# Graph attention with residual and LayerNorm: unit splits ahead of the join in a batch's last tile

**Trace summary.** One profiled execution on the slowest core, in us unless ns is written; L12 is line 12 of the kernel. 1 busy time (PEld: TensorE's weight loads), 2 busy tenths in 40 slices (PEclk: granted clock), 3 DMA queues, 4 the chain that ended last, 5 costly groups with the idle time before them and its releaser, 6 DMA issues.

```text
span 1897.7 us, 27357 instructions
## 1 busy us (share of the span) xinstructions
PE 1864.1 (98%) x8209; PEld 1542.3 (81%) x8209; DVE 1606.9 (85%) x2803; ACT 1170.4 (62%) x1583; POOL 635.1 (33%) x647
## 2 busy tenths in 40 slices
PE   8999999999999999999999999999999999999994
PEld 7887888888888888888888888888888888888883
DVE  6788888888888888888888888888888888888886
ACT  6556665666665566655666655666556666556653
POOL 0133323333333233333333333343323343333333
PEclk9999999999999999999999999999999999999997
DMA  6454554455444554544454445545444544455541
GB/s 223 113 139 127 142 136 125 135 145 145 125 135 124 144 135 140 137 127 135 144 144 126 135 125 143 136 139 137 125 137 137 151 127 128 129 142 140 147 106 71
DMA packets 389488, 256.28 MB, mean 135 GB/s; under 512 B 338128, under 2 KB 338128, under 8 KB 389328
## 3 DMA queue, kind: packets, MB, share of 16 engines
q1 hardware_dynamic: 389456, 255.91, 48.8%
HBM read 105.91 MB, written 67.11 MB: 91 GB/s over the span
## 4 chain that ended last, share of the span: by engine, by line
PE 95%; DVE 2%; DMA 1%; issue 1%; ACT 0%; POOL 0%; SPq 0%; DVEq 0%; POOLq 0%; ACTq 0%
PE units L459 71%; PE units L483 24%; DMA turning<-turning 1%; DVE xT_lo L699 0%; DVE stats L849 0%; ACT turning L548 0%; DMA x_sb<-in_x 0%; DVE p_sb L839 0%; PE units L423 0%; POOL rstd L379 0%; DVE wh_lo L722 0%; DVE v_sb L830 0%; DVE stats L950 0%; DVE prod L727 0%; DVE x_joined L714 0%
## 5 line engine op out<-in xcount | busy, mean ns | idle before, releaser
L459 PE MATMUL units<-w_hi,xT_hi 128*128 128x512 f32 x2048 | 797.7, 390 | 2.1 <-DVE w_lo L962 2.1
L459 PE MATMUL units<-w_lo,xT_hi 128*128 128x512 f32 x2048 | 797.2, 389 | 0.0
L459 PE MATMUL units<-w_hi,xT_lo 128*128 128x512 f32 x2048 | 797.2, 389 | 0.0
L459 PEld LDWEIGHTS units<-w_hi,xT_hi 128*128 128x128 f32 x2048 | 384.9, 188 | 82.5 <-DVE xT_lo L699 2.7
L459 PEld LDWEIGHTS units<-w_lo,xT_hi 128*128 128x128 f32 x2048 | 384.9, 188 | 79.7
L459 PEld LDWEIGHTS units<-w_hi,xT_lo 128*128 128x128 f32 x2048 | 384.8, 188 | 79.9
L376 POOL TENSOR_TENSOR var_eps<-mean_var,eps 128x1 f32<-128x1 f32 x128 | 86.0, 672 | 980.8 <-DVE mean_var L860 980.8
L369 POOL TENSOR_TENSOR x_sb<-p_sb,x_sb 128x1024 f32<-128x1024 f32 x126 | 327.2, 2597 | 242.7 <-DVE p_sb L839 242.4
L483 PE MATMUL units<-wh_hi,adjT 128*128 128x512 f32 x1024 | 399.6, 390 | 2.2 <-DVE wh_lo L722 2.2
L483 PE MATMUL units<-wh_lo,adjT 128*128 128x512 f32 x1024 | 399.4, 390 | 0.0
L722 DVE TENSOR_TENSOR wh_lo<-units,wh_hi 128x512 fp32r<-128x512 f32 x256 | 175.1, 684 | 157.7 <-ACT wh_hi L596 157.6
(11 more groups left out here) (65 smaller groups left out, 1359.0 us busy)
## 6 DMA issues: line engine op xcount, KB each, us to landing
x_sb<-in_x SPq DMA_DIRECT2D x128, 512.0 KB, 3.4
out<-x_sb SPq DMA_DIRECT2D x128, 512.0 KB, 2.6
adj_int<-in_adj SPq DMA_DIRECT2D x128, 256.0 KB, 2.8
v_sb<-in_W SPq DMA_DIRECT2D x8, 256.0 KB, 6.9
x_sb<-in_W SPq DMA_DIRECT2D x8, 256.0 KB, 7.6
adjT_b<-adj_b SPq DMA_TRANSPOSE x128, 2.5
turning<-turning SPq DMA_TRANSPOSE x126, 4.5
p_sb<-in_a SPq DMA_DIRECT2D x1, 1024.0 KB, 10.9
```

Source lines behind the costliest of these rows:

```text
L459: mm = pe.matmul(bank, xs[:, t % 2, k, :], ws[:, k, cols(c)], start=(k == 0 and i == 0), stop=(k == K - 1 and i == 2))
```

**Timings so far.**

| what | value |
| --- | --- |
| time, median of 3 runs | 1900.23 us (1898.84 to 1900.29) |
| the profiled execution's own time | 1899.63 us |
| its span | 1897.7 us |
| TensorE busy | 1864.1 us (98%) |
| VectorE busy | 1606.9 us (85%) |
| ScalarE busy | 1170.4 us (62%) |
| GpSimd busy | 635.1 us (33%) |
| granted TensorE clock, mean | 0.994 |

**Computes.**

```python
Wh = jnp.matmul(h, W)                      # h is x: (32, 512, 1024), float32
Wh = Wh.reshape(B, N, H, F).transpose(0, 2, 1, 3)
Wh1 = jnp.matmul(Wh, a[:, :, :F, :])
Wh2 = jnp.matmul(Wh, a[:, :, F:, :])
e = jax.nn.leaky_relu(Wh1 + Wh2, negative_slope=ALPHA)
att = jax.nn.softmax(jnp.where((adj == 0)[:, None, :, :], NEG_INF, e), axis=-1)
att = att * adj_weight[:, None, :, :]      # adj_weight is adj
h_prime = jnp.matmul(att, Wh)              # then elu
x = _layernorm(x + elu(h_prime))
```

**Patch.** On VectorE, in a batch's last tile (t == T - 1), split_wh and score of the first unit come ahead of the join of the next batch's tile 0, and split_x of that tile moves from there to behind the aggregation's scale 5. On ScalarE, in the last tile, split_joined and part_planes move behind the split of the second unit. On the DMA queue, in the last tile, the adjacency is turned first, then the x of a batch ahead is loaded, and the planes are turned last.

```diff
             def batch(q, s, before, more, run):        # sync
                 for t in range(T):
...
+                    if turns_x and t < T - 1:
+                        sp.wait_ge(planes_done, n + 1)
                     if run == 0:
-                        wait_for_turns(q, s, t, turns_x)
+                        sp.wait_ge(adj_float, n + 1)
...
                         load_adj(q2, s2, t2, run)
+                    if turns_x and t < T - 1:
+                        turn_x()
                     if run == 0:
-                        if turns_x:
-                            turn_x()
                         turn_adj(t)
+                    if turns_x and t == T - 1:
+                        sp.wait_ge(planes_done, n + 1)
                     if t > 0:
                         load_next(q, s, t - 1, before, more, run)
+                    if turns_x and t == T - 1:
+                        turn_x()
...
             def batch(q, s, before, more, run):        # scalar
...
-                    if by_dma:
+                    if by_dma and t < T - 1:
                         split_joined(*after(q, s, before, t + 1))
...
-                        if more or t < T - 2:
+                        if t < T - 1 and (more or t < T - 2):
                             part_planes(*after(q, s, before, t + 2))
...
                     split_wh(q, s, t, 1, run)
+                    if by_dma and t == T - 1:
+                        split_joined(*after(q, s, before, t + 1))
+                        part_planes(*after(q, s, before, t + 2))
...
             def batch(q, s, before, more, run):        # vector
...
+                    if t == T - 1:
+                        split_wh(q, s, t, 0, before, run)
+                        score(q, s, t, 0)
                     if by_dma:
                         join(q1, s1, t1, b1)
                     if before > 0:
                         elu(qp, 1 - s, t)
-                    if by_dma:
-                        split_x(q1, s1, t1, False)
-                    split_wh(q, s, t, 0, before, run)
-                    score(q, s, t, 0)
+                    if t < T - 1:
+                        if by_dma:
+                            split_x(q1, s1, t1, False)
+                        split_wh(q, s, t, 0, before, run)
+                        score(q, s, t, 0)
...
                 scale(q, s, 5, before, run)
+                if more and run == 0:
+                    qn, sn = (q, 1) if s == 0 else (q + 1, 0)
+                    split_x(qn, sn, 0, False)
```

More of the change, by code:

```diff
@@ L270, in turn_x @@
                                        ).then_inc(xT_in, 16)
-            def wait_for_turns(q, s, t, turns_x):
-                n = 8 * q + 4 * s + t
-                if turns_x:
-                    sp.wait_ge(planes_done, n + 1)
-                sp.wait_ge(adj_float, n + 1)
             def store_before(q, s, t, before, run):
@@ L300, in batch @@
                 for t in range(T):
-                    turns_x = more or t < T - 2
+                    n = 8 * q + 4 * s + t
+                    turns_x = run == 0 and (more or t < T - 2)
                     if t > 0:
                         store_before(q, s, t - 1, before, run)
+                    if turns_x and t < T - 1:
+                        sp.wait_ge(planes_done, n + 1)
                     if run == 0:
-                        wait_for_turns(q, s, t, turns_x)
+                        sp.wait_ge(adj_float, n + 1)
                     if more or t < T - 2:
                         if run == 0:
-                            sp.wait_ge(size_done, 8 * q + 4 * s + t + 1)
+                            sp.wait_ge(size_done, n + 1)
                         else:
-                            sp.wait_ge(adjT_done, 8 * q + 4 * s + t + 1)
-                            sp.wait_ge(deg_done, 8 * q + 4 * s + t + 1)
+                            sp.wait_ge(adjT_done, n + 1)
+                            sp.wait_ge(deg_done, n + 1)
                         q2, s2, _, t2 = after(q, s, 0, t + 2)
                         load_adj(q2, s2, t2, run)
+                    if turns_x and t < T - 1:
+                        turn_x()
                     if run == 0:
-                        if turns_x:
-                            turn_x()
                         turn_adj(t)
+                    if turns_x and t == T - 1:
+                        sp.wait_ge(planes_done, n + 1)
                     if t > 0:
                         load_next(q, s, t - 1, before, more, run)
+                    if turns_x and t == T - 1:
+                        turn_x()
                 store_before(q, s, T - 1, before, run)
```

**Predicted.** TensorE was taken to bound the kernel. Only the wait for xT_lo was counted, 0.06 us in each of 31 batches, hence 2 us more: 1902 us, with a range of 1897.5 to 1927 us.

**Outcome.** The kernel now needs 2.6% more time.

The changed kernel takes 1949.64 us (median of 6 runs, 1947.51 to 1953.2) against 1900.10 us before (6 runs, 1896.74 to 1900.36): 49.5 us more, a ratio of 1.0264 with a 95% interval of 1.0253 to 1.0275.

A forecast was written before the change was run, and what follows sets the result against it.

The forecast's parts named there:

- third deadline: xT_lo of the next batch, now after scale 5: margin zero, a wait of 0 to 0.3 us, 31 times, taken as 0.06.
- strongest counter-case: Residual under row_bounds: half of 2.2 us falls there, wh_lo and xT_lo about 1 us late, 1931 us; slower had 0.46.
- the sum of the likeliest case: Waits for xT_lo of 0.06 us in 31 batches, 2 us more, giving 1902 us; the same had chance 0.50.
- the whole delay of the chain: VectorE's chain behind the count in the last tile: 0.35 us later, scales 4 and 5 running to 942.5.
- The first deadline: wh_lo of unit (3, 0): norm starts near 924.9, split near 926.7 instead of 928.72, with no wait to remove.
- It can only bring waits in: TensorE's matmuls: none is removed and the steady state has no gap, so the change could add waits but save none.
- The second deadline: wh_lo of unit (3, 1): done near 932.9, needed by TensorE at 933.9, so it holds by 1 us.
- The tail: The end after TensorE's last matmul: hardly depends on the change.

**Why the prediction was wrong.**

**The main cause.** The kernel went from 1900.10 to 1949.64 us. In a batch's last tile the changed order puts VectorE's elu behind the first unit's split and right ahead of count (each row's ones in the adjacency) and row_bounds (four small operations that give the softmax its bounds). The elu's end releases GpSimd's residual, an add over 128x1024 that runs 2.4 us. masked, the first operation of row_bounds, with 4 elements to a partition, then takes 1.87 us instead of 0.17 in nearly every batch, and what stands behind it on VectorE, the second unit's split and the next batch's xT_lo, misses TensorE's deadlines. With the residual held until row_bounds are done, and no other change, masked took 0.17 us again and the time fell from 1949.64 to 1909.74 us: 39.9 of the 49.5 us. The other 9.9 us are a wait for xT_lo, for which the place of its split and a remnant of the same contention stand together (third deadline, below). With only the elu moved in the kernel before, masked took 1.86 us and the kernel 1936.08 us.

**The step that failed.** The prediction named this as its strongest counter-case ("elu now sets off the residual at 931.1, under row_bounds"), but left the term out of the sum of the likeliest case and put 0.35 us for the whole delay of the chain. It measured 1.70 us more on masked. The counter-case took half of a 2.2 us slowing, 1 us in a batch, and came to 1931 us; three quarters of the 2.2 were real, and the waits came to 1.67 us in the batch that was measured. The range ended at 1927 us, below the counter-case's own price, although slower was given a chance of 0.46. A collision that the trace before showed in two tiles of every batch (xT_lo at 3.50 us for two instead of 1.30, beside the residual) should have been in the sum as soon as the change moved the residual's start under another operation.

What was open was which operations of VectorE the residual holds up: in the kernel before masked took 169 to 171 ns in all 32 batches and never ran beside one. The traces show it. Operations that read one operand from PSUM do not grow (wh_lo beside a residual took 0.69 us in the kernel before). xT_lo and e_act, with both operands in SBUF, do, and so does masked, a plain tensor_scalar from SBUF to SBUF. The count (seen, with an accumulator) kept its 0.67 us, though it began 0.15 us ahead of the residual; with ScalarE's norm moved, one count began 0.32 us before a residual's end and still took 0.68 us. The Trainium skill's page "SBUF — State Buffer", section "Who interferes with whom", says that VectorE's second pair of SBUF ports is GpSimd's, that between GpSimd and a VectorE operation in a two-port mode the one who comes second is blocked for the other's whole instruction, and that tensor_scalar can enter such a mode ("not the form that also writes out its accumulator"). The trace agrees: masked began 0.56 us behind the residual and ended at 954.97, the residual at 954.94, and the count, which is the form with the accumulator, did not grow in the one case above.

**The first deadline, wh_lo of the last tile's first unit, was said to come 2 us earlier: right.** GpSimd's small factors were no longer slowed (0.19 and 0.55 us instead of 1.21 and 1.39), and the norm started 1.67 us behind mean_var; the sum had 1.8. But "there was no wait to remove" missed one: the kernel before waits 2.2 us a single time, in its third batch, where the join waited for its planes until 167.62, xT_lo took 3.47 us, and both stood ahead of the split that TensorE wanted. Right behind that wait its clock fell:

```profile
174.15 0.50 PE L483 MATMUL units<-wh_hi,adjT 128*128 128x512 f32 x1 [2.15 <-DVE wh_lo L722]
...
176.07 0.63 PE L483 MATMUL units<-wh_hi,adjT 128*128 128x512 f32 x1
176.50 0.63 PE L483 MATMUL units<-wh_lo,adjT 128*128 128x512 f32 x1
```

```profile
core 0: us, PE busy (x) PEld busy (x) DVE busy (x) ACT busy (x) POOL busy (x), PEclk, DMA share, GB/s
174.00:179.00 5.00, 4.85 (x14) 3.90 (x15) 4.79 (x14) 0.08 (x1) 0.00 (x0) 0.66 0.97 184
```

The matmuls from 175.22 to 178.21 start 0.43 us apart, and the granted clock of 174 to 179 us is 0.66, with 1.00 from 150 to 174 and from 179 to 200: for this stretch TensorE had the lower of its two levels, 1.2 GHz, which cost 1.6 us. With the 2.4 us of the wait itself that is 4.0 us. In the orders without steady waits that wait is gone, and the kernel is slightly faster than before: 1896.50 us with ScalarE's norm behind the split, 1896.97 us with the residual held and split_x sooner, against 1899.86 and 1900.45. In the traces of both the granted clock from 10 to 1860 us is 1.00 and no such wait is left, so these 4.0 us cover the 3.4 and 3.5 us by which they are faster. "It can only bring waits in" was too strong by that much.

**The second deadline, wh_lo of the second unit ("it holds by 1 us"): it was missed.** The matmul started 0.95 us late in the batch measured, and the step behind it was 0.10 us longer, because masked took 1.70 us more than the sum had. Without contention on masked it does hold: with the residual held there is not one such wait.

**The third deadline, xT_lo ("a margin of zero", 0 to 9 us, taken as 2): mis-sized.** With the residual held it cost 9.9 us, and those went when split_x was moved two scales forward as well (1909.74 to 1896.97 us). In the batch measured the first matmul started 0.35 us late and the step behind it was 0.11 us longer, where the sum had taken 0.06 us. Part of this is the contention again. The prediction had 11.5 us from the start of count to the start of xT_lo; with the residual held it was 11.93, and e_act, over which the held residual now ran, took 0.63 us instead of 0.23. By an estimate from these rows xT_lo would have come in time, or nearly so, without those 0.40 us, so the zero margin was about right and what fell on it was not. No run separates the two. In the changed kernel itself the wait for xT_lo cost 21.0 us: with split_x alone moved forward the time fell from 1949.64 to 1928.65. The two savings, 39.9 and 21.0, sum to more than the 49.5 lost, since some 11 us of the wait for xT_lo needed both the slow masked and the late split, and either edit removes them.

**The planes turned behind the adjacency were given no term: right.** That part alone, in the kernel before, took 1899.68 against 1899.86 us.

**The tail was said to be unaffected.** It held: from TensorE's last matmul to the last norm it is 16.30 us in the trace before (1873.16 to 1889.46) and 16.27 in the one after (1923.22 to 1939.49).

**What to carry to other kernels.**

When a change moves an operation that releases work on GpSimd, write down what VectorE will be doing in those microseconds, and price each of its operations from the row of one that already ran beside that work; if the trace has such a collision, it belongs in the sum and not in the counter-case. Where an engine without idle time sets the pace, look for the slack that stands on other waits: here one norm ahead of a split made the difference between 49.5 us lost and 3.4 us won. A deadline met with zero margin in a sum should be priced as missed by some tenths, times the number of rounds. And when an experiment holds a piece of work back, look at what it runs beside in its new place before calling the contention gone.

**What the runs showed of the hardware.**

A VectorE operation of 128x4 elements was held 1.70 us beyond its 0.17 us beside a GpSimd add, and it ended with that add. The effect follows the kind of operation and not its size: a scalar_tensor_tensor of 128x64 with both inputs in SBUF went from 0.23 to 0.63 us beside such an add, and wh_lo, of 128x512 with one input in PSUM, stayed at 0.69 us. After a wait of 2.2 us TensorE ran 3.4 us at half its clock. And a wait of TensorE costs more than its idle time: beyond the 0.79 us in the row, the gap between the starts was 0.95 us over the usual step, and the step behind it was 0.10 us longer.
